# One-bank steps in the PSUM ring, and another order for the setup, in a two-layer adaLN/attention/FFN kernel

## The chip, the cores and the metric

The kernel runs on one core of one Trainium2 chip. The metric is the device time of one execution in microseconds. Three runs of the kernel before took 1780.8, 1781.5 and 1783.6 us (median 1781.5). One more execution was profiled.

## The reference, cut to what matters

There are 8 sequences of 512 tokens with 256 features, and two layers, each a conditioning block followed by a feed-forward block, each layer added to its input. What is computed, in short:

```python
# layer 0: mixture of experts (8 routed, 2 of them chosen per token, and 2 shared), then a linear map with LoRA
logits = (x @ wt.T + g @ wg.T) / 2
topk_w, topk_idx = top_k(softmax(logits), 2); topk_w /= topk_w.sum()
y_all = (leaky(x @ w_gate[e]) * (x @ w_up[e])) @ w_down[e]
y = sum over the chosen two of topk_w * y_all + (leaky(x @ sw_gate) * (x @ sw_up)) @ sw_down
x = x + (y @ int4_quantized(kernel) + bias + (y @ a) @ b)
# layer 1: causal attention, 16 heads of 64, one key and one value for all heads, a null key, a positional bias
xn = layernorm(x); q = l2norm(xn @ Wq); k, v = split(xn @ Wkv); k = l2norm(k)
h = silu(ln(pos @ w0 + b0)); h = silu(ln(h @ w1 + b1)); bias = (h @ w2 + b2)[i - j + n - 1]
sim = 8 * q @ k.T + bias, masked; out = layernorm(softmax(sim) @ v @ Wout)
# layer 1: feed-forward 256 -> 704 -> 256 with inputs and weights quantised to FP4 in blocks of 16
x = x + fp4(silu(fp4(out) @ fp4(w_gate).T) * (fp4(out) @ fp4(w_up).T)) @ fp4(w_down).T
```

## The kernel before

**Setup** (to 77.7 us of the profile). It loads the weights and prepares them. SP issues most loads in a fixed order; ACT issues the loads of `Wq` and `Wout` (`L925`, `L929`) and of small rows; GpSimd (POOL) issues those of `w_down`, `Wkv`, the biases and gains. The **positional network** has two layers (`pos_layer(0)`, `pos_layer(1)`), each a chain: DVE makes the row and its layer norm, POOL one power, ACT the SiLU, PE transposes (`L1007`), ACT copies, PE multiplies (`L1015`, then `L1019`). Its result is stored 16 x 128 times to DRAM (`bias_rows`, `L907`) and read back skewed as `sb_toeplitz`. Beside it stand: the expert weights split into a high and a low part (`stage_high` on ACT, `low_parts` on DVE, `L1103`, through two staging buffers), the int4 quantisation and the LoRA product (`L1110` to `L1121`), and the **null chain** (from `L1126`) that multiplies the null key into `Wq` (`L1147`, `L1151`). Each engine runs its own program in order and waits on semaphores.

**Main part.** The work of a batch (one sequence set of 512 tokens) is cut into steps with short names. Those the text speaks of: `XT` transposes of x, `RT` router, `E` gate and up of one expert, `D` its down product, `LN`/`NT` layer norm and its transposes, `KV`, `Q`, `QT` keys, queries and their transposes, `S` scores of two heads, `M` bias, maximum and subtraction (DVE), `X` exponential (ACT), `T` transposes of the probabilities (`L1631`), `Tr` their copies (ACT or DVE), `PV` product with the values (`L1643`), `WN`/`WO` null part and output product (`L1654`, `L1660`), `XF`/`XQ` FP4 of the input, `GU` gate and up, `HF`/`HT` FP4 and transposes of the hidden, `DN` down. An `r` behind a name is the step that reads the result on ACT or DVE. `WF`, `WT`, `WD`, `WM` are done once: FP4 and transposes of the feed-forward weights, and the down weights multiplied by layer 0's linear map.

Most results of PE go to a **ring** of four PSUM banks (`ring0`, `ring1` of two banks each). Before, steps of `ONE_BANK` take one bank; all others take an aligned pair, also where a half is enough; a step waits until the readers of its banks have freed them (`unit`, `ring_freed`). `scores`, `probs_t` and `attn_out` have banks of their own.

The order of steps on each engine is made when the program is built: `schedule` lays out five sections from a table of costs (`parts`, `latency`) and a table of wanted times (`WANTED`): a first one (layer 0 of batch 0 with the once-only work), one for batch 0 with the next batch's layer 0, the one that is repeated six times, one without a next batch, and the last output tile. In a section the attention of a batch runs while the output steps of the batch before and layer 0 of the next one are laid between. An engine follows its list strictly.

```python
def banks_of(kind, at):
    if kind in ONE_BANK:
        return (at,)
    at = (at + 1) // 2 * 2 % BANKS
    return at, at + 1
```

## Time and profile before

| | |
|---|---|
| Runs | 1780.8, 1781.5, 1783.6 us |
| Profiled execution | 1781.75 us, its span 1779.9 us |
| Mean granted TensorE clock | 0.972 |
| PE busy | 1605.2 us (90%) |
| DVE, ACT, POOL busy | 1303.3 us (73%), 872.9 us (49%), 178.6 us (10%) |
| PE waits for ACT's copies of probabilities | 31.5 us in 51 waits |
| Store of the positional bias to DRAM | 5120 KB, 53.8 us from issue to landing |

The time that the runs measure is 1.85 us longer than the span from the first to the last instruction. Of the engines PE has by far the largest share, and its idle time is what an order of steps can take away. The granted clock is the share of full speed at which TensorE ran; a stretch in which it is 0.5 costs each matmul about twice its time.

### The profile page before, as it was taken

The page shows a single profiled execution, that of the slowest core. Times are in us where ns is not written, and L with a number is a line of the kernel's source. Part 1 is how long each engine was busy: PE and PEld are TensorE (multiplying, and loading weights), DVE is VectorE, ACT ScalarE, POOL GpSimd, SP SyncE. Part 2 cuts the span into 40 slices and gives each one's busy share as a digit, 9 for nine tenths or more (in the row PEclk, how much of TensorE's full clock was granted, in tenths as well). Part 3 has the DMA queues.
Part 4 walks back from the last instruction along what each step waited for, and adds up shares of the span by engine and source line. Part 5 has one row for each costly group of instructions (what it writes and reads, how often), then busy time and mean ns, then how long its engine had stood idle before and what let it go on. Part 6 is the DMA issues. An engine that isn't in the chain of part 4 may idle for free. (4 is left out here: it accounts for less than half of the span.)

```text
span 1779.9 us, 28633 instructions
## 1 busy us (share of the span) xinstructions
PE 1605.2 (90%) x9332; PEld 1136.7 (64%) x9332; DVE 1303.3 (73%) x3778; ACT 872.9 (49%) x2323; POOL 178.6 (10%) x149
## 2 busy tenths in 40 slices
PE   2487899999999999999999999999999999998785
PEld 2275667767766776667766776667766776665553
DVE  3595687877777777767777877777777877777663
ACT  1122445555466445555466445555466445565540
POOL 1000100020001100020001100020001100020000
PEclk9699899999999999999999999999999999999997
DMA  6491000000000000000000000000000000000000
GB/s 177 90 126 54 13 1 4 4 16 4 4 4 16 1 4 4 4 16 4 4 4 16 1 4 4 4 16 4 4 4 15 1 4 4 4 4 4 4 4 6
DMA packets 24407, 29.50 MB, mean 17 GB/s; under 512 B 2814, under 2 KB 19238, under 8 KB 24262
## 3 DMA queue, kind: packets, MB, share of 16 engines
q1 hardware_dynamic: 21632, 23.86, 6.2%
...
## 5 line engine op out<-in xcount | busy, mean ns | idle before, releaser
L1419 ACT ACTIVATE sb_late<-sb_late,sb_minus_max 128x512 f32<-128x512 f32 (+3 forms) x512 | 284.9, 557 | 149.3 <-DVE sb_minus_max L1909 143.4
L1909 DVE CUSTOM_DVE_ANT_0 sb_late<-scores,sb_toeplitz,sb_null_s 128x512 f32<-128x512 f32 (+3 forms) x512 | 270.6, 546 | 92.5 <-PE scores L1621 52.2
L1423 ACT ACTIVATE sb_late<-probs_t 128x512 f32<-128x512 f32 (+3 forms) x445 | 196.0, 440 | 241.7 <-PE probs_t L1631 217.9
L1631 PE MATMUL probs_t<-sb_ident,sb_late 128*128 128x128 f32 x1280 | 233.1, 280 | 35.7 <-ACT sb_late L1423 31.5
L1631 PEld LDWEIGHTS probs_t<-sb_ident,sb_late 128*128 128x128 f32 x1280 | 151.2, 141 | 97.1 <-issue 64.1
L1643 PE MATMUL attn_out<-sb_late,sb_values 128*64 128x256 f32 x1280 | 167.1, 390 | 4.5 <-DVE sb_late L1943 2.8
L1533 PE MATMUL ring<-sb_down_w,sb_hidT 128*128 128x256 f32 x640 | 157.2, 389 | 6.0 <-DVE sb_hidT L1800 5.9
L1533 PEld LDWEIGHTS ring<-sb_down_w,sb_hidT 128*128 128x128 f32 x640 | 117.8, 192 | 29.3 <-DVE sb_hidT L1800 8.4
L1320 POOL TENSOR_TENSOR sb_qss<-sb_qss,sb_minus_half 128x16 f32<-128x16 f32 x32 | 93.0, 2906 | 379.4 <-DVE sb_qss L1878 378.8
L1660 PE MATMUL ring<-sb_wout_w,sb_late 128*128 128x256 f32 x512 | 123.3, 397 | 0.0
L1643 PEld LDWEIGHTS attn_out<-sb_late,sb_values 128*64 128x64 f32 x1280 | 81.5, 136 | 62.2 <-issue 28.2
L1590 PE MATMUL ring<-sb_wq_w,sb_xnT 128*128 128x512 f32 x256 | 118.3, 606 | 1.4 <-DVE sb_q_low L1895 1.4
L1621 PE MATMUL scores<-sb_k_high,sb_q_high 64*128 64x512 f32 (+3 forms) x512 | 110.9, 430 | 0.0
L1660 PEld LDWEIGHTS ring<-sb_wout_w,sb_late 128*128 128x128 f32 x512 | 100.0, 200 | 15.2 <-issue 1.5
L1373 ACT ACTIVATE sb_hidT<-ring 128x512 f32<-128x512 f32 x80 | 47.6, 596 | 117.4 <-PE ring L1522 117.3
L1693 PE MATMUL ring<-sb_fd_w,sb_late 128*128 128x256 f32 x384 | 93.5, 395 | 3.8 <-ACT sb_late L1456 3.5
L1419 ACT ACTIVATION_READ_ACCUMULATOR sb_late<-sb_late,sb_minus_max 128x1 f32 x512 | 96.2, 188 | 0.0
L1820 DVE SCALAR_TENSOR_TENSOR sb_x_tok<-ring,sb_weights,sb_x_tok 128x256 f32<-128x256 f32 x224 | 92.6, 476 | 3.9 <-PE ring L1533 3.9
L1677 PE MATMUL ring<-sb_fg_w,sb_late 128*128 128x352 f32 x256 | 90.4, 476 | 4.3 <-DVE sb_x L1820 3.1
L1439 ACT ACTIVATE sb_rinv<-attn_out 128x256 f32<-128x256 f32 x128 | 48.2, 377 | 84.6 <-PE attn_out L1648 83.9
L1677 PE MATMUL ring<-sb_fu_w,sb_late 128*128 128x352 f32 x256 | 87.1, 463 | 0.0
L1949 DVE BATCH_NORM_STATS2 sb_stats<-ring 128x6 f32<-128x256 f32 x32 | 13.8, 432 | 97.1 <-PE ring L1662 97.1
...
## 6 DMA issues: line engine op xcount, KB each, us to landing
bias_rows<-sb_xnT SPq DMA_DIRECT2D x1, 5120.0 KB, 53.8
...
```

The costliest lines, as they stand in the source:

```text
L1320: pool.tensor_tensor(qss[:, t % 2, 2, :], qss[:, t % 2, 1, :], minus_half[:, :], ALU.pow).then_inc(q_rn, 1)
L1419: act.activation(prob[:, n % 3, 0:width], prob[:, n % 3, 0:width], ACT.Exp, scale=-1.0, bias=minus_max[:, n:n + 1], accum_out=row_sum[:, n ...
L1423: copy_probs(act, q, n, lambda out, in_: act.activation(out, in_, ACT.Copy))
L1533: mm = pe.matmul(w[:, t * D:(t + 1) * D], hidT[:, place(e) % HIDS, t * P:(t + 1) * P], down_w[:, e, :], start=True, stop=True)
L1590: mm = pe.matmul(w[:, half * 512:(half + 1) * 512], xnT[:, c, t * P:(t + 1) * P], wq_w[:, c, half * 512:(half + 1) * 512], start=(c == 0), ...
L1621: mm = pe.matmul(scores[r][:, 0:width], a[rows, :], b[rows, 0:width], start=(n == 0), stop=(n == len(products) - 1), tile_position=(r * DH ...
L1631: mm = pe.transpose(probs_t[:, j * P:(j + 1) * P], prob[:, n % 3, j * P:(j + 1) * P], ident[:, :])
L1643: mm = pe.matmul(attn_out[r * DH:(r + 1) * DH, 0:2 * P], values[:, j, :], probT[:, (2 * i + r) % PAIRS, j, :, :].rearrange("p h t -> p (h ...
L1660: pe.matmul(w[:, 0:D], oT[:, j, :], wout_w[:, j, :], start=(j == 0), stop=False)
L1677: mm = pe.matmul(w[:, k * 512:k * 512 + HH], xqT[:, c, :], fw[:, c, half * HH:(half + 1) * HH], start=(c == 0), stop=(c == DC - 1))
L1693: mm = pe.matmul(w[:, 0:D], hT[:, k, :], fd_w[:, k, :], start=(k == 0), stop=(k == HK - 1))
L1909: dve.tensor_tensor_reduce(prob[:, n % 3, 0:width], scores[n % 2][:, 0:width], toeplitz[:, h, SEQ - width:SEQ], -1.0, null_s[:, t % 2, 1, ...
```

## The change

Every step of the ring takes one bank. The steps that took two are cut in two: `XT`, `E` (gate and up apart), `D` (two token tiles each), `KV`, `Q`, `GU` (gate and up apart), `HT`, and of the once-only work `WT`, `WD`, `WM` (`WGRP` 4 to 2, so five groups and not three, and the four filling transposes `L1546` go). What reads a half is cut as well, so `hidT` gets its maximum after the gate half and its product after the up half. The table of costs and the latencies have other values, the next step is picked by `max(start, target)`, and `WANTED` has new numbers in all five sections, so the order of all steps is another. ACT, DVE and PE do the same arithmetic on the same elements.

In the setup, ACT's loads of `Wq` and `Wout` are issued by SP between the second and the third load of expert weights; POOL issues its loads after the first layer's power; on PE the first positional layer stands ahead of the LoRA transposes, and the second ahead of the null product; ACT makes two high parts after each layer; DVE does the low parts later and both positional layers before the null chain, so that `bias_rows` is stored ahead of it.

```diff
...
 EXPERTS = (8, 0, 1, 2, 3, 9, 4, 5, 6, 7)
 HIDS = 3
-WGRP = 4
+WGRP = 2
...
-        "E": "T2.8", "Er": "A.6 V1.35", "D": "T1.73", "Dr": "V1.57" if i < NE else "V1.14",
...
+        "E": "T1.43", "Er": "V.68" if i % 2 else "A.6 V.68", "D": "T.87", "Dr": "V.79" if i // 2 < NE else "V.6",
...
-ONE_BANK = {"QT", "WO", "XQ", "DN", "RT", "KT", "WN"}
 BANKS = 4
...
 WANTED = (
     {
-        "D": (-197775, -78315, 88751, -183605, -177723, -201374, 87668, 311731, -109791, 22474,),
+        "D": (6660, -19698, -1707, 9082, -250370, -51055, -52440, -81580, -256473, 62553, -21640, -40529, -113931,
+               -264372, -279422, 37710, -28190, -62100, 3697, -33270,),
...
 def latency(a, b):
 
-    return 200 if a == "T" else 160 if b == "T" else 60
+    return 0 if a == b == "T" else 200 if a == "T" else 260 if b == "T" else 130
 
 
 def freed_by(kind, i):
 
+    if kind == "GU":
+        return "SU" if i % 2 else "SI", i // 2
     return FREED_BY[kind], i
 
 
 def banks_of(kind, at):
 
-    if kind in ONE_BANK:
-        return (at,)
-    at = (at + 1) // 2 * 2 % BANKS
-    return at, at + 1
+    return (at,)
 
 
...
-            key = (start, not urgent, target[s], s)
+            key = (max(start, target[s]), not urgent, target[s], s)
             if best is None or key < best[0]:
                 best = (key, s, engine, start, length)
...
             needed = {}
             for k in banks:
-                for bank, count in [holder[k]] if holder[k] else [(m, 0) for m in {k // 2 * 2, k}]:
+                for bank, count in [holder[k]] if holder[k] else [(k, 0)]:
                     needed[bank] = max(count, needed.get(bank, 0))
...
+                        if n == 2:
+                            sp.dma_start(wq_w[:, :, :], wq.rearrange("(c p) n -> p c n", p=P)).then_inc(ld_null, 16)
+                            for r in range(2):
+                                for g in range(H // PG):
+                                    rows_of = wout[(PG * g + 2 * r) * DH:(PG * g + 2 * r + 2) * DH, :]
+                                    sp.dma_start(wout_w[r * DH:(r + 1) * DH, 2 * g:2 * g + 2, :],
+                                                 rows_of.rearrange("(c d) n -> d c n", c=2)).then_inc(ld_null, 16)
                         if n >= 2:
                             sp.wait_ge(stage_low, n - 1)
                         sp.dma_start(stage[:, n % 2, 0:NE, :], w[:, c * P:(c + 1) * P, :].rearrange("e p m -> p e m"))\
...
-                    for r in range(2):
-                        for g in range(H // PG):
-                            rows_of = wout[(PG * g + 2 * r) * DH:(PG * g + 2 * r + 2) * DH, :]
-                            act.dma_start(wout_w[r * DH:(r + 1) * DH, 2 * g:2 * g + 2, :],
-                                          rows_of.rearrange("(c d) n -> d c n", c=2)).then_inc(ld_null, 16)
-
                     for layer in range(2):
-                        if layer == 1:
-
-                            for n, high in enumerate((gate_high, gate_high, up_high, up_high)):
-                                act.wait_ge(stage_loaded[n], 32)
-                                act.activation(high[:, n % DC, :, :].bitcast(F32R), stage[:, n % 2, :, :], ACT.Copy)\
-                                   .then_inc(stage_high, 1)
                         act.wait_ge(pos_pre, layer + 1)
                         act.activation(ph_act[:, :, :], ph[:, :, :], ACT.Silu).then_inc(pos_act, 1)
                         act.wait_ge(pos_T, layer + 1)
                         act.activation(phT[:, :, :], ring[0][:, :], ACT.Copy).then_inc(pos_copied, 1)
+                        high = (gate_high, up_high)[layer]
+                        for c in range(DC):
+                            act.wait_ge(stage_loaded[layer * DC + c], 32)
+                            act.activation(high[:, c, :, :].bitcast(F32R), stage[:, c, :, :], ACT.Copy)\
+                               .then_inc(stage_high, 1)
 
...
 
+                    def pos_pow(layer):
+                        pool.wait_ge(pos_var, layer + 1)
+                        pool.tensor_tensor(prstd[:, :], pvar[:, :], minus_half[:, 0:TT], ALU.pow).then_inc(pos_rstd, 1)
+
+                    pool.wait_ge(pool_set, POOL_SET)
+                    pos_pow(0)
                     pool.dma_start(down_w[:, 0:NE, :], w_down.rearrange("e m n -> m e n")).then_inc(ld_moe, 16)
                     pool.dma_start(down_w[:, NE:NX, :], sw_down.rearrange("(e m) n -> m e n", m=M)).then_inc(ld_moe, 16)
                     for c in range(DC):
...
                     pool.partition_all_reduce(kmax[:, 1:2], kmax[:, 0:1], P, bass.bass_isa.ReduceOp.max)\
                         .then_inc(kmax_all, 1)
+                    pos_pow(1)
                     pool.wait_ge(nss_ready, 1)
                     pool.tensor_tensor(null_ss[:, 1:2], null_ss[:, 0:1], minus_half[0:1, 0:1], ALU.pow)\
                         .then_inc(nrn_ready, 1)
-                    pos_pow(1)
...
-                    pe.wait_ge(ld_kern, 48)
-                    for c in range(DC):
-                        mm = pe.transpose(attn_out[0:RANK, c * P:(c + 1) * P], n_a[:, c, :], ident[:, :])
-                    mm.then_inc(pe_lora, 1)
 
...
+                    pe.wait_ge(ld_kern, 48)
+                    for c in range(DC):
+                        mm = pe.transpose(attn_out[0:RANK, c * P:(c + 1) * P], n_a[:, c, :], ident[:, :])
+                    mm.then_inc(pe_lora, 1)
                     pe.wait_ge(lora_copied, 1)
                     for c in range(DC):
                         mm = pe.matmul(scores[1][:, c * D:(c + 1) * D], aT[:, c * P:(c + 1) * P], n_b[:, :],
                                        start=True, stop=True)
                     mm.then_inc(pe_lora, 1)
 
+                    pos_layer(1)
                     pe.wait_ge(nullk_ready, 1)
                     pe.matmul(probs_t[:, 0:DH], ones_row[:, :], null_rows[:, 1, :], start=True, stop=True)\
                         .then_inc(pe_null, 1)
-                    pos_layer(1)
 
                     pe.wait_ge(nullv_ready, 1)
...
 
                     pos_layer(0)
-                    low_parts(range(0, DC))
...
                                       n_kern[:, :, :], ALU.add).then_inc(ffn0_ready, 1)
+                    low_parts(range(0, DC))
+                    pos_layer(1)
                     low_parts(range(DC, 2 * DC))
+                    dve.wait_ge(pos_h, 2)
+                    dve.wait_ge(cleared, CLEARED)
+                    dve.tensor_scalar(rows[:, 0:SEQ], scores[0][0:H, :], n_b2[:, 0:1], None, ALU.add)\
+                       .then_inc(rows_ready, 1)
 
...
-            def expert(sec, q, e):
-
-                w = unit(sec, "E", e)
-                read(pe, sec, "XT", 0)
-                for i, (high, low) in enumerate(((gate_high, gate_low), (up_high, up_low))):
-                    steps = [(a, b, c) for a, b in ((high, x_high), (high, x_low), (low, x_high)) for c in range(DC)]
-                    for n, (a, b, c) in enumerate(steps):
-                        mm = pe.matmul(w[:, i * SEQ:(i + 1) * SEQ], a[:, c, e, :].bitcast(F32R),
-                                       b[:, c, :].bitcast(F32R), start=(n == 0), stop=(n == len(steps) - 1))
+            def expert(sec, q, i):
+
+                w = unit(sec, "E", i)
+                for c in range(DC):
+                    read(pe, sec, "XT", c)
+                e = i // 2
+                high, low = (up_high, up_low) if i % 2 else (gate_high, gate_low)
+                steps = [(a, b, c) for a, b in ((high, x_high), (high, x_low), (low, x_high)) for c in range(DC)]
+                for n, (a, b, c) in enumerate(steps):
+                    mm = pe.matmul(w[:, :], a[:, c, e, :].bitcast(F32R), b[:, c, :].bitcast(F32R), start=(n == 0),
+                                   stop=(n == len(steps) - 1))
                 mm.then_inc(ring_filled, 1)
 
...
+            def down(sec, q, i):
+
+                w = unit(sec, "D", i)
+                e, half = i // 2, i % 2
+                read(pe, sec, "E", 2 * e + 1)
                 if sec.first:
                     read(pe, sec, "WM", place(e) // WGRP)
-                for t in range(TT):
-                    mm = pe.matmul(w[:, t * D:(t + 1) * D], hidT[:, place(e) % HIDS, t * P:(t + 1) * P],
+                for k in range(2):
+                    t = 2 * half + k
+                    mm = pe.matmul(w[:, k * D:(k + 1) * D], hidT[:, place(e) % HIDS, t * P:(t + 1) * P],
                                    down_w[:, e, :], start=True, stop=True)
                 mm.then_inc(ring_filled, 1)
...
+            def expert(sec, q, i):
+
+                w = filled(sec, "E", i)
+                k = place(i // 2)
                 hidden = hidT[:, k % HIDS, :]
-                dve.wait_ge(leak_ready, done(q * NX, k))
-                dve.tensor_tensor(hidden, w[:, 0:SEQ], hidden, ALU.max).then_inc(leaky_ready, 1)
-                dve.wait_ge(leaky_ready, done(q * NX, k))
-                dve.tensor_tensor(hidden, w[:, SEQ:2 * SEQ], hidden, ALU.mult)\
-                   .then_inc(ring_freed[sec.bank("E", e)], 1)
```

DVE in the setup, before. `L1096` is the end of the first positional layer, `L1103` the low parts (`sb_gate_low`, `sb_up_low`), `L1110` to `L1121` the int4 part, `L1126` the null chain's first row.

```order
L1096 TENSOR_TENSOR sb_ph<-sb_ph,sb_pos_rowsb 128x1024
L1103 TENSOR_TENSOR sb_gate_low<-sb_stage,sb_gate_high 128x1280 x2
L1110 TENSOR_REDUCE sb_kmax<-sb_n_kern 128x1
L1113 COPY sb_aT<-attn_out 16x256
L1115 TENSOR_SCALAR sb_kmax<-sb_kmax 128x1
L1116 RECIPROCAL sb_kmax<-sb_kmax 128x1
L1117 TENSOR_SCALAR sb_n_kern<-sb_n_kern,sb_kmax 128x512
L1118 TENSOR_SCALAR sb_n_kern<-sb_n_kern 128x512
L1119 TENSOR_SCALAR sb_n_kern<-sb_n_kern,sb_kmax 128x512
L1121 TENSOR_TENSOR sb_kv<-scores,sb_n_kern 128x512
L1103 TENSOR_TENSOR sb_up_low<-sb_stage,sb_up_high 128x1280 x2
L1126 TENSOR_SCALAR sb_null_b<-sb_null_b 128x16
```

DVE in the setup, after, from the int4 part's last row on. `L1098` begins the second positional layer, `L1145` makes the rows that are stored.

```order
L1138 TENSOR_TENSOR sb_kv<-scores,sb_n_kern 128x512
L1121 TENSOR_TENSOR sb_gate_low<-sb_stage,sb_gate_high 128x1280 x2
L1098 TENSOR_TENSOR sb_ph<-ring,sb_pos_rowsb 128x256 x4
L1102 BN_STATS sb_pstats<-sb_ph 128x6 x4
L1105 BN_AGGR sb_pmv<-sb_pstats 128x2 x4
L1107 TENSOR_SCALAR sb_pvar<-sb_pmv 128x4
L1110 TENSOR_SCALAR sb_ph<-sb_ph,sb_pmv,sb_prstd 128x256 x4
L1114 TENSOR_TENSOR sb_ph<-sb_ph,sb_pos_rowsb 128x1024
L1121 TENSOR_TENSOR sb_up_low<-sb_stage,sb_up_high 128x1280 x2
L1145 TENSOR_SCALAR sb_xnT<-scores,sb_n_b 16x512
L1149 TENSOR_SCALAR sb_null_b<-sb_null_b 128x16
```

The low parts moved behind the int4 part, two of them into the second layer's trip over ACT and PE, and the null chain behind that layer.

PE at the front of a batch in the repeated section, before: `XT` (`L1500`), two heads' scores, `T`, and `PV` with its two transposes (`L1643`, `L1648`).

```order
L1500 MATMUL ring<-sb_ident,sb_x_tok 128x128 x8
L1621 MATMUL scores<-sb_mask_row,sb_mask_one 128x128 x2
L1621 MATMUL scores<-sb_k_high,sb_q_high 128x128 x2
L1621 MATMUL scores<-sb_k_low,sb_q_high 128x128 x2
L1621 MATMUL scores<-sb_k_high,sb_q_low 128x128 x2
L1631 MATMUL probs_t<-sb_ident,sb_late 128x128
L1643 MATMUL attn_out<-sb_late,sb_values 64x256 x8
L1648 MATMUL attn_out<-sb_ident,sb_rden 128x128 x2
L1510 MATMUL ring<-sb_router_w,sb_x_high 128x16 x2
L1510 MATMUL ring<-sb_router_w,sb_x_low 128x16 x2
```

The router's last two rows stand four times in all, and behind them one `T` and `WN` (`L1654`). The same place after: `L1520` is `XT`, `L1674` is `WN`, `L1680` is `WO`.

```order
L1663 MATMUL attn_out<-sb_late,sb_values 64x256 x8
L1668 MATMUL attn_out<-sb_ident,sb_rden 128x128 x2
L1641 MATMUL scores<-sb_mask_row,sb_mask_one 128x128 x2
L1641 MATMUL scores<-sb_k_high,sb_q_high 128x128 x2
L1641 MATMUL scores<-sb_k_low,sb_q_high 128x128 x2
L1641 MATMUL scores<-sb_k_high,sb_q_low 128x128 x2
L1520 MATMUL ring<-sb_ident,sb_x_tok 128x128 x4
L1651 MATMUL probs_t<-sb_ident,sb_late 128x128
L1520 MATMUL ring<-sb_ident,sb_x_tok 128x128 x4
L1674 MATMUL ring<-sb_ident,sb_null_n 128x128
L1651 MATMUL probs_t<-sb_ident,sb_late 128x128
L1680 MATMUL ring<-sb_wout_w,sb_late 128x256 x8
```

`XT` moved from before the last `PV` of the batch before to behind it, in two halves, and the router from between that `PV` and `WN` to behind `WO`.

PE at the end of a batch in the repeated section, before: `NT` (`L1565`), `T`, `KV` (`L1575`).

```order
L1643 MATMUL attn_out<-sb_late,sb_values 64x256 x8
L1648 MATMUL attn_out<-sb_ident,sb_rden 128x128 x2
L1565 MATMUL ring<-sb_ident,sb_qn 128x128 x8
L1631 MATMUL probs_t<-sb_ident,sb_late 128x128 x4
L1575 MATMUL ring<-sb_kv_w,sb_xnT 128x144 x8
```

The same place after: `NT` is `L1585`, `KV` is `L1595`.

```order
L1585 MATMUL ring<-sb_ident,sb_qn 128x128 x8
L1663 MATMUL attn_out<-sb_late,sb_values 64x256 x8
L1668 MATMUL attn_out<-sb_ident,sb_rden 128x128 x2
L1651 MATMUL probs_t<-sb_ident,sb_late 128x128 x4
L1595 MATMUL ring<-sb_kv_w,sb_xnT 128x144 x8
```

`PV` moved from ahead of `NT` to between `NT` and `KV`.

## Rows read from the trace of the kernel before

**Rows 1.** Busy time by stage: stretch in us, length, engines (instructions), granted clock, DMA, GB/s
```profile
0.00:77.70 77.70, 23.32 (x80) 14.70 (x80) 31.65 (x80) 10.30 (x9) 9.16 (x21) 0.82 0.54 138
77.70:184.60 106.90, 84.11 (x370) 65.03 (x371) 79.46 (x139) 25.75 (x44) 9.38 (x6) 0.89 0.54 85
184.60:368.00 183.40, 178.16 (x1072) 126.27 (x1071) 142.26 (x429) 100.18 (x277) 20.04 (x15) 0.99 0.02 6
568.70:769.50 200.80, 193.16 (x1145) 137.43 (x1144) 153.68 (x458) 107.26 (x288) 21.17 (x16) 0.99 0.02 6
970.50:1169.90 199.40, 191.60 (x1146) 136.30 (x1145) 153.80 (x458) 107.23 (x288) 21.16 (x16) 1.00 0.02 6
1571.00:1748.40 177.40, 148.26 (x911) 98.82 (x909) 115.02 (x360) 91.04 (x260) 12.46 (x11) 0.96 0.01 4
```
**Rows 2.** Waits of PE from 568.7 to 1370.5 us (four batches): us in total, times, longest
```profile
PE probs_t L1631 <- ACT sb_late L1423: 12.4, 20, 0.8
PE ring L1654 <- DVE sb_late L1943: 5.4, 4, 1.4
PE ring L1575 <- ACT sb_xnT L1381: 3.5, 4, 0.9
PE ring L1500 <- DMA sb_x_tok<-in_x_dram: 3.4, 4, 1.0
```
**Rows 3.** Timeline of PE: start us, us, instruction, idle before it and its releaser
```profile
112.87 0.62 PE L1522 MATMUL ring<-sb_x_high,sb_up_low 128*128 128x512 f32 x2
113.33 0.62 PE L1522 MATMUL ring<-sb_x_high,sb_gate_high 128*128 128x512 f32 x2
...
580.99 5.31 PE L1660 MATMUL ring<-sb_wout_w,sb_late 128*128 128x256 f32 x16
...
1663.09 3.62 PE L1660 MATMUL ring<-sb_wout_w,sb_late 128*128 128x256 f32 x16
```
**Rows 4.** Timeline of the setup, all engines (SPq: a transfer is issued)
```profile
7.45 1.06 SPq L880 DMA_DIRECT2D sb_n_b<-in_L_cond_b_dram  x1
...
23.26 1.67 DVE L1074 SCALAR_TENSOR_TENSOR sb_ph<-sb_pos_rowsb,sb_pos 128x256 f32<-128x256 f32 x4 [15.43 <-DMA sb_n_b<-in_L_cond_b_dram]
...
35.10 5.51 PE L1015 MATMUL ring<-sb_n_w,sb_phT 128*128 128x256 f32 x16 [1.11 <-ACT sb_phT L942]
36.24 2.89 DVE L1103 TENSOR_TENSOR sb_gate_low<-sb_stage,sb_gate_high 128x1280 fp32r<-128x1280 f32 x2 [5.36 <-ACT sb_gate_high L937]
...
39.65 0.40 DVE L1113 COPY sb_aT<-attn_out 16x256 f32<-16x256 f32 x1
...
42.17 0.69 DVE L1121 TENSOR_TENSOR sb_kv<-scores,sb_n_kern 128x512 f32<-128x512 f32 x1
...
48.15 0.17 DVE L1126 TENSOR_SCALAR sb_null_b<-sb_null_b 128x16 f32<-128x16 f32 x1
...
56.98 1.42 DVE L1080 TENSOR_TENSOR sb_ph<-ring,sb_pos_rowsb 128x256 f32<-128x256 f32 x4
...
72.90 0.65 SPq L907 DMA_DIRECT2D bias_rows<-sb_xnT  x1
...
76.05 0.41 DVE L1159 COPY sb_null_w<-attn_out 16x256 f32<-16x256 f32 x1 [3.17 <-PE attn_out L1039]
```
**Rows 5.** Busy time while the setup waits for its inputs, columns as in rows 1
```profile
15.00:20.00 5.00, 0.00 (x0) 0.00 (x0) 0.00 (x0) 1.28 (x1) 0.00 (x0) 1.00 0.98 268
```
**Rows 6.** Timeline of the first batch's front: DVE quantising, PE before the first scores
```profile
133.29 1.63 DVE L737 TENSOR_TENSOR sb_late<-sb_late 128x1408 f32<-128x1408 f32 x1
...
167.35 3.60 PE L1590 MATMUL ring<-sb_wq_w,sb_xnT 128*128 128x512 f32 x8
...
180.23 1.94 PE L1599 MATMUL ring<-sb_ident,sb_qn 128*128 128x128 f32 x8 [8.27 <-DVE sb_qn L1887]
182.90 6.68 PE L1590 MATMUL ring<-sb_wq_w,sb_xnT 128*128 128x512 f32 x8 [0.72 <-DVE sb_q_low L1895]
```
**Rows 7.** Waits of PE from 1571 to 1779.9 us
```profile
PE ring L1686 <- DVE sb_late L740: 11.3, 2, 8.3
```

582 lines of the change are left out of this document (284 added, 298 removed), and 344 rows, old and new, of tables (WANTED, w).

## The prediction, written before the changed kernel was run

> **What bounds the kernel now.** I read the busy time by stage first. It shows a setup of 77.7 us with 23.3 us of PE, a front of the first batch of 106.9 us with 84.1 us of PE, then batches in which PE is nearly full: 193.2 us busy of 200.8, and six such batches; the last one without a successor has 148.3 of 177.4 [rows 1]. In the batches PE is the bound. An order can give back only its idle time, 7.6 us a batch, and the time that it loses to the clock.
>
> Next the waits of PE over four repeated batches. The named ones are for `Tr`'s copies on ACT (12.4 us), for the last output tile of the batch before in front of `WN` (5.4, four times 1.4), for `NT`'s copies in front of `KV` (3.5) and for the load of x in front of `XT` (3.4): 24.7 us in four batches, 6.2 each [rows 2]. Then the timeline of PE behind such a wait: the 16 passes of `WO` that follow the wait for `WN` take 5.31 us, the same elsewhere 3.62 [rows 3]. The granted clock is 0.99 in that batch, 1.00 in the one from 970.5 us, which is 1.4 us shorter [rows 1]. Of the six rows of this kind four stand at 0.99. So the wait in front of `WN` costs its 1.4 us and, in four batches of six, 1.7 us more at half clock, 1.2 instead of 2.4 GHz.
>
> Last the setup's timeline. DVE has nothing until 23.26 us, when the positional network's last small load has landed, though SP had issued it by 8.5 us [rows 4]. Meanwhile the transfer engines are 0.98 busy at 268 GB/s [rows 5]: ACT's and POOL's weights are moved beside it. From there one chain leads to the end at 76.5 us.
>
> **The setup.** I put the new chain together from rows 4, starting at t0, the landing of the positional loads.
> - Layer 0 up to the end of its product on PE: 23.26 to 40.61, 17.35 us. It no longer waits behind the int4 rows.
> - LoRA transposes, copy, product and the int4 sum, now behind it: 39.65 to 42.86 for what stood from the copy on, and about 0.6 for the transposes ahead: 3.8 us.
> - Two low parts: 2.9 us.
> - Layer 1 to the store of the bias rows: 56.98 to 72.90, 15.9 us. The other two low parts (2.9 us) now lie in the 8 us in which this layer is on ACT and PE; ACT makes their high parts there too, so at most 1 us of them comes out: 0.3.
> - Null chain: 48.15 to 56.98, 8.8 us, and 0.4 for the last copy. PE's null product (4 us) runs beside it.
>
> Sum: 17.35 + 3.8 + 2.9 + 15.9 + 0.3 + 8.8 + 0.4 = 49.5 us behind t0, against 76.46 - 23.26 = 53.2 before: 3.7 us from the order alone. For t0 no row of before shows these loads alone. It can't be before 8.5 us, when the last is issued, nor need it be after 23.3. I take 13, near the early end: all that competes from ACT (2 MB) and POOL (1.25 MB and small ones) is issued later. The setup ends at 62.5, 14 us earlier; the bounds are 58 and 72.8 (18.5 and 3.7). What moved must land in time: some 5 MB at 268 GB/s take 19 us, so they are in by about 35, and `Wq` is wanted at about 53. The bias rows start some 19 us earlier, and their readers wait for nothing today.
>
> By the Trainium skill's "DMA: Bandwidth & Descriptors", "Queues, rings and completion order", each transfer engine takes turns between the queues that have work. By that rule, too, SP's queue has the engines to itself once ACT's and POOL's big loads are gone, and t0 would be at the early end; by "Issuing engines are not separate DMA queues" of the same page, moving `Wq` from ACT to SP would by itself give nothing, and only its place behind the positional loads does. The 0.98 of rows 5 agrees with shared engines.
>
> **The first batch's front.** Four of 27 quantising rows (three of 1.6 us as the row shown, one of 0.9: 5.7 us) leave DVE's full stretch for its hole behind the layer norm; half of the `WT` transposes go into PE's wait of 8.27 us before `QT`; the squares no longer stand behind `KT`'s two copies. The `Q` after that hole takes 6.68 us, 3.60 before it [rows 6]. The `WT` in the hole may spare part of the half clock. Together up to 12 us, nothing if the chain through layer norm and queries sets the length anyway; I take 6.
>
> **The repeated batches.** Behind the last `PV` PE now has two scores, both `XT` halves and a `T` (some 1.7 us) before `WN`; before, the wait came although the router (1.8 us) stood there, because on DVE the part of `XT` that it reads stood ahead of the output. That has moved behind it. `XT` comes 7 us into the batch instead of 4, so x has landed; `PV` (2.1 us) stands between `NT` and `KV`. These three waits are 12.3 us of the 24.7, 3.1 a batch [rows 2]; with them goes the half clock, 1.1 a batch in the mean. Of the waits for `Tr`, 3.1 a batch, I take half away, 1.5: some come between `XQ` and `GU`, where scores now stand, the rest where heads follow each other with little beside them. Gain: 5.7.
>
> Against it: PE has 38 more steps a batch. Two expert units in a row follow each other 0.46 us apart, as do passes within one [rows 3], so a cut costs PE nothing while a bank is free. ACT gets about 1.5 us more for split copies and DVE 0.5, both with over 45 us idle a batch [rows 1]. But runs of five and six ring steps now stand together, and each needs a bank that DVE or ACT has freed while quantising rows of 0.8 us lie in the way; this wait is in no row of before. Bounds: 0, and 9 us or more (ten such steps a batch). I take 1.5, near the row of two units without a gap. Net 4.2 a batch, 25 us in six; at most 7.6 + 1.1 = 8.7 a batch, 52.
>
> Batch 0's attention with the next layer 0 has 5.2 us idle in 183.4 [rows 1]; I cost it at nothing. In the last batch `XQ` and the third `GU` now come behind more attention, so the wait for `HT`'s quantised input (11.3 us in two [rows 7]) can grow by 3 us; elsewhere in its 29 us of idle time as much may go. Nothing for both, with 4 us either way.
>
> **The sum**, against the profiled execution of 1781.75 us (span 1779.9 and 1.85 around it), 0.25 above the median of the runs: -14 - 6 - 25 = -45, so 1737 us; on the median's base the same.
>
> **Rivals.**
> 1. The holes move but do not close. PE's waits for `Tr` come from a chain of scores, maximum, exponential, transposes and copy, and an order that takes one away makes another. Then the six batches stay at 200.6, and setup and front give 20: 1761 us. For it: the biggest wait is spread over 20 places of at most 0.8 us. Against it: half of the named time sits at three fixed places for which the new order has cover.
> 2. The positional loads land no earlier (3.7 in place of 14), as they are many short rows and another load of SP follows at once: 1747 us.
> 3. Slower: the ring chokes. With halves PE finishes a bank every 0.9 to 1.4 us and the reader needs 0.7 to 0.8 us plus what is ahead of it; a stop of 1 us in each of ten runs a batch, and 1.7 us of half clock behind two of them, are 13.4 us. Less the 5.7 this is +7.7 a batch, +46 in six, less 20: 1808 us. It decides from new stops of 5.7 + 20/6 = 9.0 us a batch on. The Trainium skill describes this rule against the change: "TensorE: Matmul & The Clock Gate", "A second HAM failure mode: psum-queue depth-cycling", where PE idles briefly between groups while it cycles through banks, and the clock falls again and again. Today's trace agrees as far as one wait of 1.4 us is followed by half clock [rows 3]; DVE's free time speaks against it.
> 4. The bank count changes nothing since PE rarely waits for a bank today; the order alone acts. Of before's waits on the ring none of rows 2 is for a freed bank. This leaves the forecast's sum as it is.
>
> **How the numbers follow.** Forecast 0.55, own range 1723 to 1751; rival 2 is 0.12 (1740 to 1759), rival 1 is 0.22 (1752 to 1772), rival 3 is 0.07, and 0.04 for something close to no change. A difference under 0.2% (3.6 us) can't be told from none. Range 1720 to 1766: it leaves out some 0.05 below and 0.14 above. Faster 0.89, same 0.04, slower 0.07.
>
> **What would show it.** DVE's first positional row at 11 to 16 us; the bias rows issued at about 53 and the main part begun at 63; batches (from one load of x to the next) of 196 us; no wait before `WN` and `KV` above 0.3 us and full clock there; `Q` after the hole below 6 us. Wrong it would be if the batches are 199 or longer, and rival 3 holds if PE waits at `E` or `D` for DVE's `hidT` or `x_tok` rows many times a batch.

## The result, and the profile after

The changed kernel takes 1718.4 us (median; 1715.9 to 1719.0 in four runs), the kernel before 1782.0 in its four. The ratio is 0.964, with a 95% interval of 0.962 to 0.965: 63.5 us or 3.6% faster. The forecast was 1737 with a range from 1720 to 1766: the sign is right, the forecast gain too small by 18.6 us. The profiled execution took 1718.08 us. The page's line of the engines (busy us, share of the span, instructions):

```profile
PE 1598.7 (93%) x9328; PEld 1143.7 (67%) x9328; DVE 1301.8 (76%) x3768; ACT 867.4 (51%) x2428; POOL 178.7 (10%) x149
```

PE does 6.5 us less and stands idle 57 us less. Where, the busy time by stage shows. I cut both traces at the same events: the end of the setup, the first statistics row of batch 0's layer norm on DVE, the end of the second `q_low` row (batch 0's first scores follow), and the start of the last pass of `PV` of batches 0, 6 and 7. After, behind the setup's 63.04 us and without the tail's 37.91 (stretch, length, busy us of each engine, granted clock, DMA share, GB/s):

```profile
63.04:126.65 63.61, 61.84 (x293) 51.93 (x294) 61.61 (x111) 14.98 (x31) 3.71 (x1) 0.97 0.83 135
126.65:153.32 26.67, 16.15 (x73) 11.56 (x71) 15.54 (x31) 10.74 (x23) 5.30 (x3) 0.79 0.00 0
153.32:348.44 195.12, 191.12 (x1112) 134.37 (x1112) 145.76 (x445) 105.79 (x299) 21.06 (x16) 0.95 0.03 9
348.44:1520.02 1171.58, 1146.59 (x6855) 824.64 (x6851) 921.13 (x2725) 635.59 (x1802) 126.39 (x96) 0.99 0.02 6
1520.02:1678.19 158.17, 138.41 (x868) 92.96 (x864) 112.36 (x350) 87.33 (x261) 12.48 (x11) 0.97 0.01 4
```

The same stretches of the kernel before, behind the setup's 77.70 [rows 1] and without the tail's 38.60:

```profile
77.70:157.96 80.26, 68.73 (x294) 54.73 (x294) 68.56 (x111) 15.22 (x27) 3.70 (x1) 0.91 0.73 114
157.96:183.60 25.64, 14.38 (x75) 9.96 (x76) 9.98 (x27) 10.53 (x17) 4.93 (x3) 0.84 0.00 0
183.60:375.10 191.50, 185.83 (x1120) 130.47 (x1118) 145.90 (x445) 104.92 (x290) 20.78 (x16) 0.99 0.03 9
375.10:1574.70 1199.60, 1154.17 (x6851) 821.33 (x6847) 921.50 (x2739) 641.60 (x1723) 127.05 (x96) 0.99 0.02 6
1574.70:1741.30 166.60, 139.89 (x862) 92.96 (x860) 111.78 (x351) 87.54 (x253) 12.46 (x11) 0.96 0.01 4
```

| stretch | forecast | measured |
|---|---|---|
| setup | -14 | -14.7 |
| setup's end to the first scores | -6 | -15.6 (-16.6 up to the layer norm, +1.0 behind it) |
| attention of batch 0 | 0 | +3.6 |
| six repeated batches | -25 | -28.0 |
| last batch | 0 | -8.4 |
| tail | 0 | -0.7 |
| sum | -45 | -63.8 |

So two terms were mis-sized: the front (setup's end to the first scores) and the last batch. The next rows show the setup. DVE's first positional row stands at 11.85 us (forecast 11 to 16), SP issues the store of the bias rows at 52.51 (forecast 53), and the last copy of the null chain ends at 61.77:

```profile
11.85 1.67 DVE L1092 SCALAR_TENSOR_TENSOR sb_ph<-sb_pos_rowsb,sb_pos 128x256 f32<-128x256 f32 x4 [3.92 <-DMA sb_n_b<-in_L_cond_b_dram]
...
52.51 0.64 SPq L935 DMA_DIRECT2D bias_rows<-sb_xnT  x1
...
61.36 0.41 DVE L1177 COPY sb_null_w<-attn_out 16x256 f32<-16x256 f32 x1 [1.16 <-PE attn_out L1057]
```

The waits of PE in the six repeated batches (us in total, times, longest), after:

```profile
PE probs_t L1651 <- ACT sb_late L1439: 16.2, 26, 1.2
PE scores L1641 <- DVE sb_minus_max L1936: 7.2, 6, 1.2
PE attn_out L1663 <- ACT sb_late L1439: 1.4, 6, 0.2
```

and the six largest of before, over its six batches:

```profile
PE probs_t L1631 <- ACT sb_late L1423: 17.8, 29, 0.8
PE ring L1654 <- DVE sb_late L1943: 8.2, 6, 1.4
PE ring L1575 <- ACT sb_xnT L1381: 5.3, 6, 0.9
PE ring L1668 <- DVE sb_late L740: 4.3, 12, 0.5
PE ring L1500 <- DMA sb_x_tok<-in_x_dram: 4.0, 5, 1.0
PE ring L1677 <- DVE sb_x L1820: 3.1, 6, 0.5
```

All waits at the ring are gone, those in front of `WN`, `KV`, `XQ`, `XT` and `GU`. None has come for a bank. One new wait stands in each batch, 1.2 us in front of the score `S22`, for a maximum that DVE makes behind a quantising row of 0.88 us (`L752`). Just behind it PE waits as long for ACT's copy in front of `T43`:

```profile
672.23 0.34 PE L1641 MATMUL scores<-sb_mask_row,sb_mask_one 64*128 64x384 bf16 x2 [1.21 <-DVE sb_minus_max L1936]
...
673.02 0.55 PE L1651 MATMUL probs_t<-sb_ident,sb_late 128*128 128x128 f32 x3
674.73 0.87 PE L1651 MATMUL probs_t<-sb_ident,sb_late 128*128 128x128 f32 x3 [1.16 <-ACT sb_late L1439]
```

The same three transposes take 0.55 us ahead of the second wait and 0.87 behind it: PE is at half clock there, 1.2 instead of 2.4 GHz. Both waits stand in all six batches, and half clock follows them in four. Of the two batches below the first has it; its record has a second stretch of half clock, from 551.8 us, and it is 2.8 us longer than the other:

```profile
536.88:733.54 196.66, 192.59 (x1145) 138.50 (x1144) 153.78 (x456) 106.25 (x301) 21.07 (x16) 0.98 0.02 6
929.96:1123.83 193.87, 189.55 (x1145) 136.49 (x1144) 153.31 (x456) 106.11 (x301) 21.06 (x16) 1.00 0.02 7
```

In all, the clock's record has 27 us of half clock in the six batches, against 14 before. So order and clock have to be told apart: at full clock throughout a batch takes 193.9 us now (the second row), and before it took 198.9:

```profile
978.11:1177.05 198.94, 191.53 (x1147) 136.29 (x1144) 153.74 (x458) 107.23 (x289) 21.16 (x16) 1.00 0.02 6
```

Of these 5.0 us the named waits are 3.1 (7.4 in this batch before, 4.3 now). The other 2.0 are busy time of PE (191.53 and 189.55) at the same number of passes, each as long as before; where they come from stays open.

### The profile page after: what moved, and what is told of

It reads as the page before. It is cut to its first block, busy times and chain, and to the rows that moved or that the text cites. A ratio compares the mean times of both kernels' runs of the same rounds, so it can differ in the third digit from the quotient of the medians.

```text
span 1716.1 us, 29312 instructions
## 1 busy us (share of the span) xinstructions
PE 1598.7 (93%) x9328; PEld 1143.7 (67%) x9328; DVE 1301.8 (76%) x3768; ACT 867.4 (51%) x2428; POOL 178.7 (10%) x149
## 4 chain that ended last, share of the span: by engine, by line
PE 83%; DVE 5%; issue 4%; ACT 3%; POOL 0%; DVEq 0%; POOLq 0%; ACTq 0%
PE ring L1544 13%; PE ring L1697 9%; PE scores L1641 9%; PE attn_out L1663 9%; PE probs_t L1651 8%; PE ring L1557 8%; PE ring L1610 6%; PE ring L1680 6%; PE ring L1713 5%; PE attn_out L1668 3%; PE ring L1619 2%; PE ring L1705 1%; ACT sb_late L1439 1%; PE ring L1595 1%; DVE sb_late L1936 1%
## 5 line engine op out<-in xcount | busy, mean ns | idle before, releaser
L1439 ACT ACTIVATE sb_late<-probs_t 128x256 f32<-128x256 f32 (+3 forms) x479 | 209.4, 437 | 254.4 <-PE probs_t L1651 235.4
L1651 PEld LDWEIGHTS probs_t<-sb_ident,sb_late 128*128 128x128 f32 x1280 | 155.0, 142 | 108.4 <-issue 76.3
L1557 PE MATMUL ring<-sb_down_w,sb_hidT 128*128 128x256 f32 x640 | 155.4, 382 | 0.0
L1610 PE MATMUL ring<-sb_wq_w,sb_xnT 128*128 128x512 f32 x256 | 123.8, 609 | 1.5 <-DVE sb_q_low L1922 1.5
L1680 PE MATMUL ring<-sb_wout_w,sb_late 128*128 128x256 f32 x512 | 116.3, 380 | 0.0
L1821 DVE TENSOR_TENSOR sb_hidT<-ring,sb_hidT 128x512 f32<-128x512 f32 x160 | 107.8, 681 | 3.9 <-PE ring L1544 2.7
L1680 PEld LDWEIGHTS ring<-sb_wout_w,sb_late 128*128 128x128 f32 x512 | 96.0, 190 | 12.6
L1641 PE MATMUL scores<-sb_mask_row,sb_mask_one 64*128 64x512 bf16 (+3 forms) x512 | 80.2, 310 | 7.5 <-DVE sb_minus_max L1936 7.4
## 6 DMA issues: line engine op xcount, KB each, us to landing
sb_down_w<-in_L_cond_w_down_dram POOLq DMA_DIRECT2D x1, 1024.0 KB, 11.7
```

The lines of the kernel that those rows point to most:

```text
L1439: copy_probs(act, q, n, lambda out, in_: act.activation(out, in_, ACT.Copy))
L1557: mm = pe.matmul(w[:, k * D:(k + 1) * D], hidT[:, place(e) % HIDS, t * P:(t + 1) * P], down_w[:, e, :], start=True, stop=True)
L1610: mm = pe.matmul(w[:, :], xnT[:, c, t * P:(t + 1) * P], wq_w[:, c, half * 512:(half + 1) * 512], start=(c == 0), stop=(c == DC - 1))
L1641: mm = pe.matmul(scores[r][:, 0:width], a[rows, :], b[rows, 0:width], start=(n == 0), stop=(n == len(products) - 1), tile_position=(r * DH ...
L1651: mm = pe.transpose(probs_t[:, j * P:(j + 1) * P], prob[:, n % 3, j * P:(j + 1) * P], ident[:, :])
L1680: pe.matmul(w[:, 0:D], oT[:, j, :], wout_w[:, j, :], start=(j == 0), stop=False)
```

## The experiments

Theory at the start: setup and main part add; in the main part the new order does the work and the bank count little; the front gained more than forecast because four quantising rows went behind the layer norm. The table gives the lengths in us in one profiled execution of each kernel, with the time at half clock in brackets; medians are of the runs.

| kernel | setup | to layer norm | to scores | attention 0 | six batches | last | tail | median |
|---|---|---|---|---|---|---|---|---|
| before | 77.7 | 80.2 (14) | 25.6 (8) | 191.5 (5) | 1199.6 (14) | 166.7 (14) | 38.6 (17) | 1782.0 |
| after | 63.0 | 63.6 (3) | 26.7 (11) | 195.1 (20) | 1171.6 (27) | 158.2 (10) | 37.9 (17) | 1718.4 |
| loads only | 65.9 | 80.4 (14) | 25.6 (8) | 192.0 (5) | 1202.4 (20) | 166.7 (14) | 38.7 (17) | 1773.7 |
| setup only | 63.5 | 81.8 (17) | 27.3 (13) | 191.5 (4) | 1204.3 (24) | 165.8 (10) | 38.8 (20) | 1773.4 |
| main part only | 76.7 | 63.8 (3) | 26.8 (11) | 191.4 (10) | 1169.8 (24) | 157.6 (10) | 37.8 (18) | 1729.8 |
| order of before | 61.9 | 74.2 (14) | 25.0 (7) | 192.0 (7) | 1187.5 (7) | 159.1 (10) | 38.6 (17) | 1748.9 |
| the same, last batch too | 61.4 | 74.9 (10) | 26.7 (13) | 192.4 (8) | 1201.6 (37) | 166.1 (14) | 38.5 (17) | 1759.8 |
| before, rows late | 77.3 | 79.4 (14) | 29.3 (14) | 191.4 (6) | 1200.2 (17) | 166.8 (14) | 38.7 (17) | 1784.6 |
| after, rows early | 61.3 | 67.5 (0) | 26.4 (15) | 194.8 (19) | 1165.9 (14) | 159.8 (14) | 38.1 (17) | 1718.3 |
| repeated `T` | 61.9 | 65.0 (7) | 27.7 (14) | 191.6 (10) | 1165.2 (3) | 158.3 (10) | 38.0 (17) | 1709.8 |
| ring filled | 62.2 | 65.1 (7) | 24.8 (4) | 195.2 (20) | 1165.1 (3) | 155.4 (0) | 33.7 (0) | 1703.6 |
| setup filled | 59.3 | 63.8 (3) | 26.7 (11) | 195.3 (20) | 1171.7 (27) | 158.2 (10) | 37.9 (17) | 1714.4 |
| both filled | 59.0 | 63.8 (3) | 23.1 (0) | 191.5 (10) | 1165.2 (3) | 155.4 (0) | 37.1 (7) | 1700.9 |
| other order, filled | 60.2 | 64.9 (7) | 24.7 (4) | 195.8 (19) | 1186.3 (27) | 157.2 (3) | 33.7 (0) | 1718.2 |

### Loads, setup and main part apart

In the first only the issues of the loads are moved, as in the change. The second is the kernel before with the whole setup of after, the third the changed kernel with the setup of before.

```diff
-                    act.dma_start(wq_w[:, :, :], wq.rearrange("(c p) n -> p c n", p=P)).then_inc(ld_null, 16)
...
+                        if n == 2:
+                            sp.dma_start(wq_w[:, :, :], wq.rearrange("(c p) n -> p c n", p=P)).then_inc(ld_null, 16)
...
+                    pos_pow(0)
                     pool.dma_start(down_w[:, 0:NE, :], w_down.rearrange("e m n -> m e n")).then_inc(ld_moe, 16)
```

> The kernel before, with only the loads moved as in the change: SP issues those of Wq and Wout between the second and the third load of expert weights, GpSimd issues its loads after the first layer's power. Programs and main part are those of before. If the positional loads were late only because of what competes with them, DVE's first positional row starts at about 12 us instead of 23.3 and the old chain of 53.2 us follows: main part begun at 65, 11 us earlier, 1770 us. Rival, other loads set the old chain as well (int4 rows, LoRA rows or Wq now come later): less than 5 us gained, 1777 or more.

> The kernel before, with the whole setup of the changed kernel (loads and programs), main part of before. If setup and main part add, the main part begins at 63.0 instead of 77.7 and all else keeps its length: 1782 - 14.7 = 1767 us. Rival, the main part's start then waits for what the earlier start uncovers (the store of the bias rows, the loads of the feed-forward weights): 1772 or more.

> The changed kernel with the setup of before. If the two add: 1718.4 + 14.7 = 1733 us, with the stretch from the setup's end to the layer norm of batch 0 at 63.7 us, batches of 195.5 and the last attention at 158. Rival, part of the front's gain comes from the other setup (later arrival of loads, clock at the start of the main part): 1738 or more.

Measured: ratios 0.9956 (0.9939 to 0.9973), 0.9951 (0.9934 to 0.9969) and 0.9713 (0.9696 to 0.9729). With the loads alone DVE starts at 11.7 us and the setup ends 11.8 us earlier, as expected; the programs add 2.4. But of the 14.2 us of setup only 8 arrive at the end in the kernel before: the front takes 3.3 us more and the six batches 4.7, with 24 us of half clock where 14 were. The main part alone gives 51.6, the setup 11.4 on top of it. So the number of the second expectation's rival came (1772 or more), but the record shows more half clock and not a wait for the store or for loads. This is more than one profile: the mean granted clock of its four runs is 0.967 to 0.970, of the seven runs of before beside them 0.969 to 0.973. The lengths add where the clock doesn't change; the total doesn't. Why the clock falls more often behind the shorter setup stays open. A few us of such a total are not the change's own.

### The order of before on one-bank steps

All steps stay cut and take one bank, but each engine's list is that of before, with two halves in a row for each whole step. The lists are written out:

```diff
 PLANS = plans()
+ORDERS = {
+    0: (
+        ("T",
+         "WD.0 WD.1 WM.0 WM.1 XT.0 XT.1 WD.2 WD.3 RT.0 WM.2 WM.3 WD.4 E.16 E.17 WM.4 D.16 D.17 E.0 E.1 E.2 E.3 D.0 "
...
+for k, orders in ORDERS.items():
+    plan = [(e, name.split(".")[0], int(name.split(".")[1]), 0) for e, names in orders for name in names.split()]
...
```

> The changed kernel (its setup, one-bank steps, cut readers) with the order of before on all engines in the first section, the one of batch 0, the repeated one and the last output tile: each cut step stands as two halves in a row where the whole step stood. Only the section without a next batch keeps the new order. Order alone acts (the bank count changes nothing): batches of 200 us, the stretch from the setup's end to the layer norm about 80 us, in all about 1781.8 - 14.7 - 8.5 = 1759 us. Cut and banks do it: batches of 196, that stretch at 64, about 1720. Between: the stretch at 74 with batches of 200 would say that the cut helps where DVE is full and nowhere else, about 1752.

For the second run the last batch's section has its old order as well, and banks as the pairs had them:

```diff
+units, at = [], 0
+for s, _ in PLANS[3][1]:
+    if s[0] not in {"QT", "WO", "XQ", "DN", "RT", "KT", "WN"} and (s[1] % 2 == 0 or s[0] == "NT"):
+        at = (at + 1) // 2 * 2 % BANKS
+    units.append((s, (at,)))
+    at = (at + (2 if s[0] == "NT" else 1)) % BANKS
```

> The run with the order of before again, and now the section without a next batch has it too (there the halves take the banks that the aligned pair took, one each). If the order made the last batch shorter, its attention grows from 159.1 to about 166 us and the whole by 7 us, to 1756. Rival, the cut steps did: it stays at 159 to 161 us, and the whole at about 1749.

Measured: 0.9825 (0.9805 to 0.9845) and 0.9865 (0.9847 to 0.9882). The profiled execution of the first took 1740.1 us, its median is 1748.9; its four runs spread to 1753.4, with mean clocks from 0.975 to 0.966. The third answer of the first expectation comes nearest. Steps cut in two on one bank each, which no run tells apart, take 5 to 6 us off the stretch to the layer norm (80.2 to 74.2 and 74.9), the order another 10.6. Beside the order's part the half clock falls from 14 to 3 us, which alone would be some 5 of the 10.6 (an estimate: half of the 11 us). In the repeated batches the waits of before are back (order of before, six batches, the three largest):

```profile
PE probs_t L1787 <- ACT sb_late L1575: 19.0, 30, 0.8
PE ring L1810 <- DVE sb_late L2106: 8.3, 6, 1.4
PE ring L1824 <- DVE sb_late L897: 4.1, 12, 0.4
```

A batch at full clock takes 197.9 us: the cut is worth 1.0 of the 5.0 us, the order 4.0. And where the last batch has its old order too, it has its old length, 166.1 against 159.1: there all 7 us are the order's. The other 4 us between the two medians can't be put down to the edit: both kernels have the same lists up to the last batch, and yet the repeated batches have 37 us of half clock in one profile and 7 in the other, and take 14 us more.

### The quantising rows

The late rows alone in the kernel before, and taken back in the changed one:

```diff
+PLANS[0] = moved(PLANS[0], (
+    ("V", ("WF", 23), ("LNX", 0)),
+    ("V", ("WF", 24), ("WF", 23)),
+    ("V", ("WF", 25), ("WF", 24)),
+    ("V", ("WF", 26), ("WF", 25)),
...
```

(Each entry puts the first step behind the second on that engine. In the changed kernel the four go behind `Er13`, `Dr9`, `Er15` and `Dr12`.)

> The kernel before, with one move in the first section: the last four quantising rows of the feed-forward weights (WF 23 to 26, 5.7 us of DVE) stand behind the layer norm's output, and the two transposes that read them (WT 4 and 5) behind KT. If DVE's load sets the stretch up to the layer norm, it shrinks from 80.2 by about 5.7 to 74.5 us, and the hole behind it stays at 25.6 us or grows by at most 2: 1781.5 - 5 = 1776 us. Rival, DVE's waits inside that stretch (11.5 us) take the place of the rows: 80 us stays and the hole grows, 1782 or more.

> The changed kernel with one move back: the last four quantising rows (WF 23 to 26, 5.7 us of DVE) stand again ahead of the layer norm of batch 0, among the last expert rows. There DVE is now busy for 61.6 of 63.6 us. If the late rows matter once the halves keep DVE full, the stretch grows by 5.7 to 69.3 us and the hole behind it shrinks by 2 to 4 (before it was 25.6 against 26.7): 1720 to 1722 us. Rival, the rows are worth nothing here as in the kernel before: 64 and 1718.

Measured: 1.0015 (1.0001 to 1.0028) against before; and 1718.3 us, 0.9648 (0.9626 to 0.9670). Busy time of the same two stretches in the kernel before with the late rows:

```profile
77.31:156.68 79.37, 68.45 (x294) 54.97 (x294) 63.32 (x108) 15.22 (x27) 3.69 (x1) 0.91 0.73 115
156.68:186.01 29.33, 17.73 (x76) 12.92 (x77) 15.65 (x31) 10.53 (x17) 4.93 (x3) 0.75 0.00 0
```

DVE does 5.2 us less (63.3 for 68.6), the stretch is 0.9 shorter and the hole 3.7 longer. So the rows were not what held the old front, and my theory falls. What takes their place are waits: with whole units DVE waits for ACT's part of `hidT` and PE for DVE's. Up to the layer norm these are, in the kernel before (two rows), with the late rows, and with the order of before on cut steps:

```profile
PE ring L1533 <- DVE sb_hidT L1800: 5.5, 5, 2.8
DVE sb_hidT L1798 <- ACT sb_hidT L1373: 4.6, 3, 2.2
...
DVE sb_hidT L1827 <- ACT sb_hidT L1402: 8.9, 6, 2.3
...
DVE sb_hidT L1957 <- ACT sb_hidT L1528: 1.8, 2, 1.2
```

Without the four rows DVE's wait grows by 4.3 us; the cut takes 2.8 us off it. In the changed kernel, where DVE is busy in 61.6 of 63.6 us, the same rows cost 3.9 us (67.5 for 63.6). There the late rows are worth something, as halves and order together had closed the waits first (DVE waits for ACT's `hidT` nowhere in that stretch). The total didn't move: that run's six batches had 14 us of half clock instead of 27 and were 5.7 us shorter.

### More work for PE, and the clock

If idle time brings the half clock, passes that compute nothing new should make the kernel faster.

```diff
-                for j in range(t + 1):
+                for j in list(range(t + 1)) * ({41: 3, 42: 2}.get(n, 1) if 0 < q < NB - 1 else 1):
                     mm = pe.transpose(probs_t[:, j * P:(j + 1) * P], prob[:, n % 3, j * P:(j + 1) * P], ident[:, :])
```

> The changed kernel, with more work for PE: in the six repeated batches the transposes of T41 are done three times and those of T42 twice, into the same place, 1.65 us of passes more a batch, just ahead of the two waits of 1.2 us (for the maximum and for ACT's copy) at which PE idles. If the half clock behind these waits comes from the idle time, it goes (20.5 us of it lie there in the profile of the changed kernel), and the batches of 196.5 come near 194: about 8 us less, 1710 us. Rival, the clock does not go by that place, or the longer T42 passes its delay on: 1718 to 1722 us.

Measured: 1709.8 us, 0.9593 (0.9580 to 0.9607). The half clock behind `T43`, which the changed kernel has in four batches, is gone from all six:

```profile
670.42 0.34 PE L1641 MATMUL scores<-sb_mask_row,sb_mask_one 64*128 64x384 bf16 x2 [0.55 <-DVE sb_minus_max L1936]
...
671.21 0.88 PE L1651 MATMUL probs_t<-sb_ident,sb_late 128*128 128x128 f32 x6
673.34 0.52 PE L1651 MATMUL probs_t<-sb_ident,sb_late 128*128 128x128 f32 x3 [1.26 <-ACT sb_late L1439]
```

The wait for `S22` shrinks by the passes that stand in it, that for `T43` stays, and the transposes behind it run at full clock (0.52 for 0.87). Five of the six batches take 191.9 to 194.5 us, together they take 6.4 less; 3.5 us more of the 8.6 lie in the attention of batch 0, which was not touched and had less half clock, so they are not shown to be the filling's.

Then the same for the other holes, by transposes of the identity into a bank that the waiting step already owns, and in the setup into `probs_t`:

```diff
+            def fill(w, n):
+                for _ in range(n):
+                    pe.transpose(w[:, 0:P], ident[:, :], ident[:, :])
...
                 w = unit(sec, "HT", i)
+                fill(w, {4: 44, 6: 60}.get(i, 0) if q == NB - 1 else 0)
...
+                    fill(85)
                     pos_layer(0)
```

> The filled idle time of the run before (T41 three times, T42 twice in the six repeated batches), and more of it: while PE waits at a step whose bank it already owns, it transposes the identity into that bank, 20 times ahead of NT0 and of QT0 of batch 0 (waits of 3.6 us each), 44 times ahead of HT4 of batch 7 (6.5 us) and of XQ3 (6.2), 60 ahead of HT6 (8.3); one takes 0.11 us at full clock. If the half clock there comes from idling, KV of batch 0 goes from 4.2 to 2.2 us, the attention of batch 0 from 195 to 191.5, DN of the last tile from 4.5 to 2.8 and its transposes from 1.5 to 0.9: 8 us less than 1709.8, about 1702. Rival, the clock there is set by what went before or the passes delay the real ones: 1708 or more.

> The changed kernel, with transposes of the identity into a bank that nothing reads, in the setup alone: 85 ahead of each of the two positional layers on PE (waits of 13.3 and 12.5 us) and 20 ahead of the null product. In the profile of the changed kernel the 8 transposes take 1.97 us, the first product 6.46 and the second 3.60, twice what such passes take later. If PE can be kept at full clock there, the chain loses 0.9 + 3.2 + 0.9 + 1.7 us and the null product some: the main part begins at about 56 instead of 63 and the whole takes 1711 us. Rival, the passes keep their length or DVE and ACT set the chain: 63 and 1718.

> Both together. If they add: 1702 - 7 = 1695 us. Rival, the earlier start shifts the waits of the main part elsewhere: 1700 or more.

Measured: 1703.6 us, 0.9552 (0.9533 to 0.9571); 1714.4, 0.9620 (0.9604 to 0.9636); both 1700.9, 0.9549 (0.9533 to 0.9565), which the interval can't tell from the first. With the ring's holes filled the last batch takes 155.4 us and the tail 33.7, both without half clock, 7 us less than 158.2 and 37.9 together; in front of the first scores 2 us go, though `KV` still took 3.9. In the run with both the tail was 37.1 us with 7 of half clock, so not all of this comes each time. In the setup the forecast was too high, 3.7 us instead of 6.7. Seven profiles with that setup unfilled ended it at 61.3 to 63.5 us, three with it filled at 59.0 to 60.2, so the filling is worth 2.7 in the mean. Positional layer of the changed kernel, then of the run with both:

```profile
20.86 1.97 PE L1021 MATMUL ring<-sb_ident,sb_ph_act 128*128 128x128 f32 x8 [13.27 <-ACT sb_ph_act L955]
23.95 6.46 PE L1029 MATMUL ring<-sb_n_w,sb_phT 128*128 128x256 f32 x16 [1.11 <-ACT sb_phT L957]
```

```profile
20.81 1.09 PE L1021 MATMUL ring<-sb_ident,sb_ph_act 128*128 128x128 f32 x8 [1.49 <-ACT sb_ph_act L955]
23.02 5.17 PE L1029 MATMUL ring<-sb_n_w,sb_phT 128*128 128x256 f32 x16 [1.11 <-ACT sb_phT L957]
```

The transposes take 1.09 instead of 1.97 us, the product behind a wait of 1.1 us only in part (5.17; I had counted on 3.2). `KV` behind such a wait is the same case. This is the fastest kernel of the study, 1.0% below the changed one.

Last, an order of the repeated section meant to avoid those two waits of 1.2 us, and without repeated transposes there. It is new on all engines; here is PE's list around the place of the two waits, in the changed kernel and now:

```diff
-T38 QT6 S20 T39 QT7 PV9 T40 S21 T41 S22 T42 T43 S23 T44 PV10 T45
+T38 S20 T39 QT6 T40 S21 T41 PV9 S22 T42 QT7 T43 S23 T44 PV10 HT2 T45
```

> The run with all idle time filled again, with another order of the repeated section: PV9, QT7 and the transposes stand between the scores S20 to S24 so that the two waits of 1.2 us in a row become several under 0.8, 17 of ACT's copies of probabilities go to DVE, and T41 and T42 are done once. If short waits far apart don't bring the half clock, the batches go from 194.3 to 193 or below without the added passes: 8 us less, 1693 us. Rival, the half clock comes back or DVE's copies delay the maxima: 195 or more a batch, 1703 or more.

Measured: 1718.2 us, 0.9632 (0.9611 to 0.9653); the rival's number holds. The batches take 195.7 to 199.1 us (the profiled execution, 1724.5 us, is the slowest of the four):

```profile
667.88 0.17 DVE L1983 SCALAR_TENSOR_TENSOR sb_null_s<-sb_kv,sb_qss 128x16 f32<-128x16 f32 x1 [2.60 <-POOL sb_qss L1402]
...
670.12 0.41 ACT L1512 ACTIVATE sb_rden<-sb_den 128x256 f32<-128x256 f32 x1 [2.37 <-DVE sb_null_n L2028]
...
671.06 0.88 PE L1720 MATMUL probs_t<-sb_ident,sb_late 128*128 128x128 f32 x3 [2.74 <-ACT sb_late L1502]
```

The two waits are gone, and one of 2.7 us stands in front of `T39` in every batch, each time with half clock behind it. It doesn't come from the copies that DVE took over, nor from late maxima: the copy of `T38` stands on ACT behind a row that needs DVE's `sb_null_n`, and DVE stands 2.60 us at its query rows until POOL has made their power (2.91 us). In the changed kernel the copy in front of `T43` stands behind the same kind of row, with 0.71 us of waiting. So the order moved the hole to another chain, and whether short waits far apart would keep the clock up was not tested. A second wait, of 1.7 us, also stands in every batch, and no half clock follows it.

## Why the prediction was right or wrong

- **Setup, right.** t0 came at 11.85 instead of 13, the chain up to the last copy took 49.9 us instead of 49.5, and it ended at 61.8 instead of 62.5 (the main part began at 63.04, forecast 63). The loads are 11.8 of the gain and the programs 2.4 (forecast 3.7). That t0 fell near the early end was a choice between bounds of 8.5 and 23.3, for which no row of before stood. Rival 2 is out.
- **Front, the step that failed.** I took 6 us from the hole behind the layer norm, "together up to 12 us". The hole gave nothing (+1.0): where one wait of 8.3 us stood before `QT`, there are now two of 3.6, in front of `NT` and `QT`, and `KV` took 4.2 us at half clock where it took 2.2. `Q` behind the hole took 6.4 us in its two halves, where the forecast had said below 6. The gain of 16.6 us lay ahead of the layer norm. DVE was busy for only 68.6 of 80.2 us there; I had called it "DVE's full stretch" without reading the row that says so, and had put the waits between DVE, ACT and PE there at nothing. The cut gives 6.0 us of it, the order 10.6, of which the late rows are 3.9. The two waits in the hole now:

```profile
PE ring L1619 <- DVE sb_qn L1914: 3.6, 1, 3.6
PE ring L1585 <- DVE sb_qn L1872: 3.6, 1, 3.6
```

- **Attention of batch 0, forecast 0.** It took 3.6 us more, with 20 us of half clock. It took 191.4 us with 10 of half clock in the run with the old setup, and 191.5 with 10 in the run with everything filled. So the length goes with the clock; what sets the clock there is open.
- **Repeated batches, right in size, in part by luck.** Forecast -4.2 a batch, measured -4.7. The fixed waits went as said; `XQ` and `GU`, which I had not counted, went too (7.4 us in six). The new stops cost 1.2 a batch where I had 1.5, but at scores and not at banks. Of the `Tr` waits I took half away, and 16.2 of 17.8 us stayed. The half clock was to give 1.1 and took some 0.5 instead (an estimate: at full clock five batches of 198.9 and a last of 197.0 would have become five of 193.9 and one of 191.2, 30.8 us in six; 28.0 were measured). These misses, and the 2.0 us of busy time at full clock that stand in no term, cancel.
- **Last batch, the second step that failed.** `HT`'s wait grew as I had said, from 3.0 to 6.5 us. Against it I set "as much may go elsewhere"; about 10 us went. With the order of before there the length is 166.1 us again, so the order did it. The main waits before (us in total, times, longest), then after:

```profile
PE probs_t L1631 <- ACT sb_late L1423: 11.3, 18, 1.0
PE ring L1686 <- DVE sb_late L740: 3.0, 1, 3.0
PE attn_out L1643 <- DVE sb_late L1943: 2.8, 2, 1.4
PE scores L1621 <- DVE sb_minus_max L1909: 2.0, 3, 1.0
```

```profile
PE probs_t L1651 <- ACT sb_late L1439: 7.6, 14, 0.9
PE ring L1705 <- DVE sb_late L761: 6.9, 2, 6.5
PE attn_out L1663 <- ACT sb_late L1439: 2.5, 4, 1.0
```

- **Rivals.** The ring did not choke (3). By the Trainium skill's "TensorE: Matmul & The Clock Gate", "A second HAM failure mode: psum-queue depth-cycling", short idle times between groups of matmuls, while PE cycles through banks, let the clock swing. This trace agrees as to the idle times, with scores in place of the ring: 2.4 us of waits in front of `S22` and `T43`, half clock behind them in four of six batches, and none once added passes fill half of the first wait. Bank count and cut together are not nothing (4): 6 us of the front and 1 us a batch. Rival 1 is part of the truth: two of the holes moved rather than closed, and in the last experiment they moved again.
